# Two fused transformer-like layers on eight cores: weight strips, identity and epsilon of the first stage rearranged

## The edit

The identity matrix is no longer loaded: GpSimd writes it with an `affine_select` over the zero tile. `w_q` and `w_k` are fetched in two pieces each, strip 0 (64 KB) and strips 1 to 3 (192 KB); strip 0 of `w_q` goes second on SyncE's queue, strip 0 of `w_k` second on ScalarE's, `vec` (biases and masks) third on ScalarE's, and the remaining strips fifth and sixth on SyncE's. The query stack of group 0 is made ahead of its key stack on all three engines. The addition of epsilon in the first normalization goes from GpSimd to VectorE. About a dozen entries in the tables of positions move by one to four steps.

```diff
-POST_AT = [{... "group": 71,
+POST_AT = [{... "group": 70,
-UP = [[68, 75, 78, 89, 92, ...
+UP = [[68, 75, 78, 89, 93, ...
-HIDDEN = [[70, 75, ...
+HIDDEN = [[70, 77, ...
...
-            224, "tsum": 225, "comb": 226, "cturn1": 229, "cT1": 228, "bias1": 234, "bias1_sb": 238}]
+            224, "tsum": 225, "comb": 226, "cturn1": 229, "cT1": 228, "bias1": 234, "bias1_sb": 240}]
-LIN2_AT = [{"vk": 209, ...}, {"vk": 235, "vk_sb": 214, "num": 215, "on": 215, ...
+LIN2_AT = [{"vk": 210, ...}, {"vk": 235, "vk_sb": 216, "num": 215, "on": 217, ...
-FILL = [7, 19, 16, 9, 12, 8, 18, 14, 13, 20]
+FILL = [7, 19, 16, 9, 12, 8, 18, 14, 13, 16]
...
-CONSTS = ["pad", "mhalf", ...
+CONSTS = ["pad", "ident", "mhalf", ...
...
         def _(sp):
             sp.dma_start(half(x_all, 0), half(xr, 0)).then_inc(x_in[0], 16)
-            sp.dma_start(w_k[:], d["w_k"]).then_inc(w_key, 16)
-            sp.dma_start(vec[:], d["vec"]).then_inc(w_vec, 16)
+            sp.dma_start(w_q[:, 0], d["w_q"][:, 0]).then_inc(w_query, 16)
             sp.dma_start(w_in0[:], d["w_in0"]).then_inc(w_in, 16)
             sp.dma_start(w_v[:], d["w_v"]).then_inc(w_val, 16)
+            sp.dma_start(w_k[:, 1:NG], d["w_k"][:, 1:NG]).then_inc(w_key_rest, 16)
+            sp.dma_start(w_q[:, 1:NG], d["w_q"][:, 1:NG]).then_inc(w_query_rest, 16)
...
             def stack(ps, uses, name, w, g):
                 pe.wait_ge(uses.read, uses.start(name))
+                if g == 1:
+                    pe.wait_ge(w_key_rest if name == "k1" else w_query_rest, 16)
                 pe.matmul(ps[:], w[:, g, :], xT[:], start=True, stop=True).then_inc(uses.made, 1)
...
             for i in range(WARM[0]):
                 warm()
-            pe.wait_ge(w_ident, 16)
+            pe.wait_ge(consts.sem, consts.after("ident"))
...
+            pe.wait_ge(w_query, 16)
+            pe.wait_ge(ga.read, ga.full("xT_1"))
+            stack(ps_b, gb, "q0", w_q, 0)
             pe.wait_ge(w_key, 16)
-            pe.wait_ge(ga.read, ga.full("xT_1"))
             stack(ps_a, ga, "k0", w_k, 0)
-            pe.wait_ge(w_query, 16)
-            stack(ps_b, gb, "q0", w_q, 0)
...
             act.dma_start(half(x_all, 1), ...).then_inc(x_in[1], 16)
-            act.dma_start(ident[:], d["ident"]).then_inc(w_ident, 16)
-            act.dma_start(w_q[:], d["w_q"]).then_inc(w_query, 16)
+            act.dma_start(w_k[:, 0], d["w_k"][:, 0]).then_inc(w_key, 16)
+            act.dma_start(vec[:], d["vec"]).then_inc(w_vec, 16)
...
             act.wait_ge(w_vec, 16)
+            stack(gb, "q0", ps_b, 1, col("mq"), col("mbq", 0))
             stack(ga, "k0", ps_a, 0, col("mk"), col("mbk", 0))
-            stack(gb, "q0", ps_b, 1, col("mq"), col("mbq", 0))
...
             for h in range(H):
                 dve.wait_ge(x_in[h], 16)
                 stats(half(x_all, h), 0, TH * h, TH, pre[h], ["stats"])
+                dve.wait_ge(pre[h].sem, pre[h].after("moments"))
+                v.tensor_scalar(rstd[:, 0, 0, TH * h:TH * (h + 1)], mv[...], EPS, None, ALU.add).then_inc(pre[h].sem, 1)
...
+            stack(gb, "q0", ps_b, 1, qs, 0, col("bq", 0))
             stack(ga, "k0", ps_a, 0, ks, 0, col("bk", 0))
-            stack(gb, "q0", ps_b, 1, qs, 0, col("bq", 0))
...
             p.memset(pad[:], 0.0).then_inc(consts.sem, 1)
+            pool.wait_ge(consts.sem, consts.after("pad"))
+            p.affine_select(ident[:], pad[:, 0, :], pattern=[[-1, P]], compare_op=ALU.not_equal, fill=1.0, base=0,
+                            channel_multiplier=1).then_inc(consts.sem, 1)
             p.memset(mhalf[:], -0.5).then_inc(consts.sem, 1)
...
             for h in range(H):
-                rsqrt(0, TH * h, TH, pre[h], ["moments", "eps"])
+                pool.wait_ge(pre[h].sem, pre[h].after("eps"))
+                p.tensor_tensor(rstd[:, 0, 1, ...], rstd[:, 0, 0, ...], mhalf[:, 0:TH], ALU.pow).then_inc(pre[h].sem, 1)
```

More of the change, by code:

```diff
@@ L63 @@
       "u0_sb": 0, "u1_sb": 10, "v_sb": 1, "k1_whole": 2, "q1_whole": 5}
-POST_AT = [{"onT": 53, "on_sb": 53, "proj": 56, "r1": 58, "z": 60, "turn2": 64, "x1": 64, "logits": 66, "group": 71,
+POST_AT = [{"onT": 53, "on_sb": 53, "proj": 56, "r1": 58, "z": 60, "turn2": 64, "x1": 64, "logits": 66, "group": 70,
            "gexp": 73, "expert": 73, "eexp": 74, "comb": 74, "cturn": 77, "cT": 77, "bias": 86, "bias_add": 82,
@@ L68 @@
            "bias": 155, "bias_add": 160, "x1_lo": 136}]
-UP = [[68, 75, 78, 89, 92, 105, 121, 125], [138, 140, 141, 147, 148, 157, 164, 173]]
-HIDDEN = [[70, 75, 89, 102, 108, 110, 120, 128], [134, 136, 142, 154, 155, 156, 168, 172]]
+UP = [[68, 75, 78, 89, 93, 105, 121, 125], [138, 140, 141, 147, 148, 157, 164, 173]]
+HIDDEN = [[70, 77, 89, 102, 108, 110, 120, 128], [134, 136, 142, 154, 155, 156, 168, 172]]
 DOWN = [[76, 84, 92, 99, 114, 121, 128, 132], [142, 145, 152, 159, 164, 172, 182, 183]]
@@ L81 @@
             "cT1": 192, "bias1": 199, "bias1_sb": 208}, {"lsum": 213, "score": 218, "top8": 219, "rep": 224, "mask":
-            224, "tsum": 225, "comb": 226, "cturn1": 229, "cT1": 228, "bias1": 234, "bias1_sb": 238}]
+            224, "tsum": 225, "comb": 226, "cturn1": 229, "cT1": 228, "bias1": 234, "bias1_sb": 240}]
 LIN_AT = [{"q": 172, "q_sb": 173, "kv": 194, "kv_sb": 199}, {"q": 205, "q_sb": 205, "kv": 207, "kv_sb": 208}]
-LIN2_AT = [{"vk": 209, "vk_sb": 210, "num": 212, "on": 212, "oT": 218, "oT_sb": 219, "pr": 222, "s1": 223}, {"vk":
-           235, "vk_sb": 214, "num": 215, "on": 215, "oT": 222, "oT_sb": 223, "pr": 228, "s1": 230}]
+LIN2_AT = [{"vk": 210, "vk_sb": 210, "num": 212, "on": 212, "oT": 218, "oT_sb": 219, "pr": 222, "s1": 223}, {"vk":
+           235, "vk_sb": 216, "num": 215, "on": 217, "oT": 222, "oT_sb": 223, "pr": 228, "s1": 230}]
 FFN1 = [184, 217]
@@ L164 @@
 FIN = ["gated", "w", "out"]
-CONSTS = ["pad", "mhalf", "b2", "fb2", "comb", "comb1", "v_zero", "v_ones", "up", "bv_wide", "decay", "ebase", "lg", "m8v", "lv"]
+CONSTS = ["pad", "ident", "mhalf", "b2", "fb2", "comb", "comb1", "v_zero", "v_ones", "up", "bv_wide", "decay", "ebase", "lg", "m8v", "lv"]
 SETUP = ["dt_half", "w_out0"]
@@ L293, in build @@
         x_in = [sem("x_in0"), sem("x_in1")]
-        w_key, w_query = sem("w_key"), sem("w_query")
-        w_ident = sem("w_ident")
+        w_key, w_query, w_key_rest, w_query_rest = (sem(n) for n in ("w_key", "w_query", "w_key_rest", "w_query_rest"))
         w_vec = sem("w_vec")
@@ L1006, in stack @@
             def stack(uses, name, ps, k, dst, g, bias):
-                dve.wait_ge(stack_hi, k + 1)
+                dve.wait_ge(stack_hi, k + 1 if k > 1 else 2 - k)
                 v.scalar_tensor_tensor(out=dst[:, g, :], in0=ps[:], scalar=bias, in1=stack_a[:, k % 2, :].bitcast(F32),
@@ L1301, in _ @@
                 stats(half(x_all, h), 0, TH * h, TH, pre[h], ["stats"])
+                dve.wait_ge(pre[h].sem, pre[h].after("moments"))
+                v.tensor_scalar(rstd[:, 0, 0, TH * h:TH * (h + 1)], mv[:, 0, TH * h:TH * (h + 1), 1], EPS, None, ALU.add).then_inc(pre[h].sem, 1)
             for h in range(H):
@@ L1383, in _ @@
             for h in range(H):
-                rsqrt(0, TH * h, TH, pre[h], ["moments", "eps"])
+                pool.wait_ge(pre[h].sem, pre[h].after("eps"))
+                p.tensor_tensor(rstd[:, 0, 1, TH * h:TH * (h + 1)], rstd[:, 0, 0, TH * h:TH * (h + 1)], mhalf[:, 0:TH],
+                                ALU.pow).then_inc(pre[h].sem, 1)
             pool.wait_ge(w_vec, 16)
```

## The computation

```python
x = L0_attn_x                                  # [8, 512, 128], float32
xn = layernorm(x)
s = ssm_block(xn)                              # in_proj, conv, gate, scan, out_proj + residual
g = silu(encoder_moe(xn))                      # 16-head attention, norm, 2-level mixture of 8 experts, norm
x = x + s * g
xn = layernorm(x)
s = linear_attention(xn)
g = silu(geglu_moe(xn))                        # top 3 of 15 experts, and a shared one
x = x + s * g

def encoder_mha(x):                            # inside encoder_moe
    q, k, v = heads(x @ wi.T + bi)             # 16 heads of 8
    attn = softmax(q @ k.T / sqrt(8))
    return (attn @ v) @ wo.T + bo
```

## Where the time went without the edit

| | |
|---|---|
| time, median of 3 (range) | 175.4 us (175.12 to 176.32) |
| the profiled execution: its time, its span | 175.14 us, 173.4 us |
| spans of the eight cores | 172.7 to 173.4 us |
| granted TensorE clock, mean of each core | 0.990 to 0.999 |
| busy: PE, DVE, ACT, POOL | 163.0, 136.5, 100.0, 77.9 us |
| chain that ended last, by engine | PE 77%, DVE 11%, DMA 4%, POOL 2% |
| DMA in the whole span | 4176 packets, 8.44 MB |

### One profiled run, no edit

How to read it: one execution, slowest core, us unless ns; L and a number is a source line. 1 busy time by engine, 2 the same in 40 slices (tenths; PEclk the granted TensorE clock), 3 DMA queues, 4 the chain that set the end, 5 groups by cost and what they waited for, 6 DMA issues and landing times.

```text
span 173.4 us, 3573 instructions; the slowest of 8 cores (172.7 to 173.4 us)
## 1 busy us (share of the span) xinstructions
PE 163.0 (94%) x1166; PEld 126.2 (73%) x1166; DVE 136.5 (79%) x402; ACT 100.0 (58%) x208; POOL 77.9 (45%) x100
## 2 busy tenths in 40 slices
PE   7889999999999999998999999999999999999980
PEld 6535466555655555556679988999899999999960
DVE  2334999886788788976568988889999899999983
ACT  2165587766675758788786855564536424443420
POOL 7329789999869898829100152200211830000000
PEclk9999999999999999999999999999999999999996
DMA  6699994000000000000000000000000000001001
GB/s 139 179 374 294 358 339 154 0 2 4 4 0 0 0 0 4 0 0 4 0 6 0 2 0 0 4 0 0 4 2 0 0 4 0 0 6 31 1 4 30
DMA packets 4176, 8.44 MB, mean 49 GB/s; under 512 B 807, under 2 KB 3006, under 8 KB 3774
## 3 DMA queue, kind: packets, MB, share of 16 engines
q1 hardware_dynamic: 3598, 7.75, 13.6%
q10 hardware_dynamic: 560, 0.46, 1.2%
HBM read 7.94 MB, written 0.26 MB: 47 GB/s over the span
## 4 chain that ended last, share of the span: by engine, by line
PE 77%; DVE 11%; DMA 4%; POOL 2%; issue 2%; ACT 1%; ACTq 1%; DVEq 0%
PE bank L497 10%; PE bank L509 9%; PE bank L479 9%; PE bank L721 8%; PE bank L607 5%; DMA w_q<-in_w_q 4%; PE bank L452 4%; PE bank L706 4%; PE bank L708 4%; PE bank L707 4%; PE bank L466 3%; PE bank L461 2%; DVE acc L1134 2%; PE bank L591 1%; PE bank L592 1%
## 5 line engine op out<-in xcount | busy, mean ns | idle before, releaser
L1015 DVE TENSOR_REDUCE nm<-bank 128x1 f32<-128x512 f32 x64 | 41.8, 685 | 8.7 <-PE bank L479 8.4
L820 ACT ACTIVATE probs<-bank 128x512 f32<-128x512 f32 x44 | 25.5, 598 | 10.5 <-PE bank L497 9.7
L497 PE MATMUL bank<-qx,ks 128*128 128x512 f32 x64 | 30.9, 488 | 0.4 <-ACT probs L820 0.4
L915 ACT ACTIVATE gel<-bank,vec 128x256 f32<-128x256 f32 x34 | 16.1, 475 | 24.5 <-PE bank L708 23.7
L479 PE MATMUL bank<-ks,qm 128*128 128x512 f32 x64 | 27.7, 441 | 1.5 <-POOL qm L1402 1.0
L1368 POOL TENSOR_SCALAR rstd<-mv 128x2 f32<-128x2 f32 x8 | 2.1, 268 | 39.8 <-DVE mv L997 39.8
L721 PE MATMUL bank<-fc,a 128*128 128x128 f32 x120 | 18.6, 278 | 1.0 <-DVE acc L1280 0.9
L1280 DVE SCALAR_TENSOR_TENSOR acc<-bank,comb_all,acc 128x128 f32<-128x128 f32 x60 | 18.0, 342 | 0.3 <-PE bank L721 0.2
L1262 DVE SCALAR_TENSOR_TENSOR a<-bank,vec,gel 128x256 f32<-128x256 f32 x34 | 16.3, 479 | 2.4 <-issue 1.4
L479 PEld LDWEIGHTS bank<-ks,qm 128*128 128x128 f32 x64 | 12.1, 189 | 8.0 <-issue 3.1
L497 PEld LDWEIGHTS bank<-qx,ks 128*128 128x128 f32 x64 | 12.0, 188 | 7.7 <-issue 3.1
(11 more groups left out here) (230 smaller groups left out, 384.8 us busy)
## 6 DMA issues: line engine op xcount, KB each, us to landing
w<-in_w SPq DMA_DIRECT2D x2, 1024.0 KB, 11.0
fc<-in_fc SPq DMA_DIRECT2D x1, 1920.0 KB, 15.8
fc<-in_fc SPq DMA_DIRECT2D x1, 960.0 KB, 17.8
rows<-in_rows SPq DMA_DIRECT2D x1, 512.0 KB
w_k<-in_w_k SPq DMA_DIRECT2D x1, 256.0 KB, 4.8
w_q<-in_w_q ACTq DMA_DIRECT2D x1, 256.0 KB, 7.7
w_dt<-in_w_dt SPq DMA_DIRECT2D x1, 256.0 KB, 5.3
sfc<-in_sfc SPq DMA_DIRECT2D x1, 256.0 KB, 9.4
```

Source lines behind the costliest of these rows:

```text
L497: pe.matmul(ps_t[j % 2][:], ks[:, g, kt * P:(kt + 1) * P], qx[:, n % 2, 2 * rp:2 * rp + 2, :], start=True, stop=True).then_inc(t_made, 1)
L820: a.activation(prob(j), ps_t[j % 2][:], ACT.Exp, scale=SCALE).then_inc(exp_done, 1)
L915: a.activation(gel[:, k % RING, :], ps_g[k % RING][:, 0:SH], ACT.Gelu, bias=bias).then_inc(gelu_done, 1)
L1015: v.tensor_reduce(nm[:, n % 2, t, r:r + 1], ps_m[i % 2][:], AX, ALU.max, negate=True).then_inc(s_read, 1)
```

## A guess before measuring

The prediction took TensorE's chain of waits from the first score matmul on as the bound. That matmul moving from 13.40 to about 11.9 us gave 175.4 - 1.5 = 173.9 us, 8 times in 10 between 172.9 and 175.1.

## On the chip

The edit saved 0.77% of the run time.

The changed kernel takes 174.0 us (median of 5, 173.84 to 174.29) against 175.18 us (median of 5) for the kernel before on the same chip: ratio 0.9923, 95% interval 0.9897 to 0.9949. Forecast were 173.9 us. The spans of the eight cores are 171.0 to 172.0 us, against 172.7 to 173.4.

What follows compares the result with a forecast made beforehand.

Steps and rivals of the forecast that it cites:

- the transfer to the end: From the first score matmul on: an earlier start ends the kernel earlier by about as much, 1.5 us.
- The whole `w_q`, landing at 9.43 us: Ahead of the first score matmul: the chain runs through this load; with strips there by about 6.3 us, the input limits.
- Epsilon on VectorE brings `xT` 0.3 us forward: In each half's normalization: one hand-over less, about 0.3 us, so the query stack starts at about 7.8 us.
- Two stacks take 2.3 us: First group on TensorE: the query stack starts at about 7.8 us and the key stack ends at 10.1 us.
- v ends at 11.85 us: TensorE's u and v matmuls end 1.74 us behind the end of the stacks, at 11.85 us.
- the first score matmul starts at 11.9: End of the start: the first score matmul moves from 13.40 to about 11.9 us, 1.5 us earlier.
- The moved positions are worth 0.2 us either way: In the schedule: the moved entries of the position tables change the time by 0.2 us either way.
- The strongest way to the other side: Second group's stacks: remaining strips landing at 16 us stall TensorE 3.5 us, giving 177.4 us; slower by over 1%: 0.06.

## Looking back

### Why the prediction was right, and where its steps missed

**The main cause.** The gain comes from making the first group's queries ahead of its keys, and it can be had only since the queries' weights are there in time. GpSimd's head masks, which every score matmul waits for, need only the queries. With the queries first, VectorE's turn on the keys runs beside the first mask; with the keys first, it stands ahead of it. The changed kernel with the keys first again starts its first score matmul at 13.14 us instead of 12.20; the gap from complete input to that matmul goes from 4.15 to 4.89 us on every core, and the time from 174.0 to 174.67 us. Of 1.32 us by which the changed kernel's median core is ahead of the kernel before near the end (its lead), 0.85 is gone. The same swap made alone in the kernel before shows no gain (ratio 1.0002, 0.9951 to 1.0054): in its trace five cores end 0.5 to 0.9 us below the median core of the kernel before, but on three the whole `w_q` lands 7.6 to 8.3 us after its issue, both stacks wait for it, and the slowest core ends at 175.1 us. On that core 1.63 us are lost by the wait and 1.14 more by TensorE's granted clock, which is 0.50 in the stacks behind it.

**The time, the range and the transfer to the end.** Forecast were 173.9 us (172.9 to 175.1), measured 174.0. The claim that what is won ahead of the first score matmul arrives at the end held: the lead is 1.06 us at 13 us and 1.10 at 128 us. That the time came within 0.1 us is luck in its parts: the start gave 1.06 us instead of 1.5, a place near 128 us that the forecast did not name gave 0.23, and the kernel before took 175.18 us beside the changed one instead of 175.4.

**The whole `w_q`, landing at 9.43 us, as what the first score matmul waits for.** Only partly. The chain of the kernel before said so for its slowest core, but there the key stack held TensorE until about 9.2 us anyway, as the next stack can start 0.93 us behind it:

```profile
8.24 1.10 PE L466 MATMUL bank<-xT,w_k 128*128 128x512 f32 x2
...
9.48 1.13 PE L466 MATMUL bank<-xT,w_q 128*128 128x512 f32 x2
```

Against the gap of 4.89 us that the order alone enforces, the late `w_q` cost 0 to 0.83 us, by core, about 0.25 in the median. Order, 0.74 us, was three times that. The forecast used the new order in its sum (queries finished a turn ahead of the keys) without seeing that most of the gain was in it.

**Epsilon on VectorE brings `xT` 0.3 us forward, so that the query stack starts at 7.8 us.** This step failed. VectorE begins the second normalization 2.68 us after its first statistics instead of 3.00, but the second half's transposes do not wait for that alone: they write the bank that ScalarE must first empty of the first half, and the first half was ready only 0.12 us earlier. So on the cores where nothing else held them 0.14 us is left (`xT` complete 4.36 us behind the first statistics against 4.50 before). On three cores TensorE was still in its zero products when the first half was ready (`xT` complete 4.65 to 4.87 us behind the first statistics); the twelve passes took 5.36 to 5.49 us there and 4.28 to 5.24 on the others. `xT` was complete at 8.05 us (8.10 before), the query stack started at 8.16, and with identity and epsilon both put back `xT` was complete at 8.11 in the trace. That trace is of the quickest of five executions; their median was 174.65 us, and 0.2 us of it is not explained by the traces, so a larger worth of the two parts in other executions is not ruled out. Fewer zero products do not release this time: with four instead of six, those three cores had `xT` earlier, but on six cores TensorE's granted clock fell to 0.50 in the stacks, on the other two the query stack took 1.77 us instead of 1.10 as well, and the time was back at 0.9991 of the kernel before. The Trainium skill says in "TensorE: Matmul & The Clock Gate", section "Part 1: The HAM clock gate", that the array's clock is set by how busy TensorE has been recently, at 1.2 or 2.4 GHz; the traces agree, with 0.50 and 1.00 granted in the same stretch of the two kernels.

**Two stacks take 2.3 us; v ends at 11.85 us, and the first score matmul starts at 11.9.** The first term was too large: 1.10 us is one stack from start to modelled end, but the next starts 0.93 us behind it, so that two take 1.96 us. That cancelled the missing 0.3 us, and the v matmuls ended at 11.86 us in the median. The last step then failed: what ends last is not v but the mask. VectorE's queries end at 11.31 us on the slowest core, the mask takes 0.95, and the matmul starts at 12.50 there, 12.20 in the median. The sum had stopped at VectorE's results and left the mask out. From the start of the query stack to the first score matmul the forecast had 4.1 us and the trace has 4.05: the right size, by two errors that cancel. So what the forecast of 11.9 us misses is the start of the query stack, 8.16 instead of 7.8 us. The start gave 1.06 us, not 1.5; of the difference 0.3 is the later matmul, and 0.14 that the forecast started from one core's 13.40 us, where the median of the cores was 13.26.

**The moved positions are worth 0.2 us either way.** They are worth nothing that the traces show: with the old tables the lead is 1.09 to 1.34 us all along, as in the changed kernel, and the time is 174.15 us. Instead 0.23 us came from a place that the forecast did not look at: a stall of VectorE near 128 us is gone. It is back when epsilon is back on GpSimd (lead 1.19 us at 128 us and 1.22 at 166). That epsilon's move takes it away is shown by this only together with the identity's; the identity adds nothing to VectorE's stream, epsilon two instructions. What the stall itself is stays open, but the traces have a hint: one 8 KB transfer on an instruction queue of the profile (q14, whose engine it does not name) falls just there. On the 24 cores with the stall it starts 0.62 to 0.91 us behind the product that is late, on the 40 without it 0.08 to 0.38 us ahead of the same product. The Trainium skill says in "Runtime: NRT & Kernel Launch", section "Instruction fetch mechanics", that an engine fetches its instructions in blocks and that the cost at a block's boundary is mostly hidden; the transfer that changes its place with two instructions more fits such a boundary, but that it causes the stall, and why it costs nothing at its new place, no run here shows.

**The strongest way to the other side: the second group's strips come late.** They did not: on the slowest core the rest of `w_q` was there at 9.0 us, 4.6 us ahead of its use.

### What to carry to other kernels

Where two results are needed but only one of them has a further engine to go through, make that one first, and load its weights so early that it can never be the one that waits: here the order was worth 0.74 us and the load protected it. A chain of waits names what came last, not what would have come last without it; before a term is taken from it, ask which other path ends just behind. Continue such a sum through every engine up to the instruction in question, read it on all cores, since the slowest sets the time, and do not take filler work off TensorE without looking at the clock of the stretch behind it.

### What the runs showed that was not expected

- The same 256 KB load, third on the same queue, took 6.2 to 7.8 us to land on the eight cores of one execution of the kernel before and 6.3 to 8.3 us in the kernel with the order alone. In the changed kernel the 64 KB strip of `w_q`, second on SyncE's queue, took 2.6 to 4.1 us, and that of `w_k`, second on ScalarE's, 3.0 to 4.7 us.
- Two zero products fewer at the start (12 passes in 5.49 us against 8 in 3.76 on core 6) cost TensorE half of its clock from about 8 to 11.5 us on six cores, and the kernel about 0.9 us of lead. In the stretch from 5 to 8 us of core 6 TensorE was busy for 2.44 us with six and 1.45 us with four. The clock column shows 1.00 there in both, but it does not prove the full clock so early: with four, on core 0, it shows 1.00 while the query stack takes 1.77 us instead of 1.10.
- With the swap of the stacks alone, one core's TensorE stood still for 1.93 us ahead of the stacks and kept its clock, another stood still for 0.80 us and fell to 0.50.
- VectorE loses 0.23 us at a certain instruction, on all eight cores alike, with no wait in the profile, and an edit of the start, 120 us earlier, makes it vanish.
- On one chip the kernel before spread from 175.21 to 177.66 us, with single cores over 1 us above the others in 13 of 22 executions. The changed kernel's five, measured at another time, lie within 173.84 to 174.29 us, and four variants of it on the chip of the 22 stay under 175.6. Early weights may be worth more in these executions than the 1.2 us of the medians; with no trace of one kept, this is not shown.
